# Self attention on one core: VectorE normalises the value products of the batch before ahead of the maxima of steps 0 and 2

**Profiler page.** The page is one execution under the profiler, slowest core; times in us unless marked ns, Lnnn a source line. Parts: engine busy times, 40 slices in busy tenths (PEclk is TensorE's granted clock), DMA queues, the critical chain, the costliest instruction groups (busy, mean ns, idle before and its releaser), DMA issues.

```text
span 1394.9 us, 21934 instructions
## 1 busy us (share of the span) xinstructions
PE 1112.3 (80%) x6263; PEld 721.6 (52%) x6273; DVE 928.9 (67%) x2496; ACT 625.3 (45%) x1947; POOL 316.6 (23%) x400
## 2 busy tenths in 40 slices
PE   3675455478989867899999999999999999734590
PEld 2453222356666643465656656556665666523580
DVE  4578998758788865867758676685776856134252
ACT  1444445445555524556445454554446545121230
POOL 1211111013112222313213131231312311013334
PEclk9856777889999989999999999999999999955696
DMA  9300000012211200000000000000000000150455
GB/s 339 138 0 31 0 0 0 1 47 80 58 45 45 60 1 1 1 1 1 1 1 1 2 0 0 0 1 1 0 0 0 0 1 1 46 195 35 124 123 141
DMA packets 42528, 53.15 MB, mean 38 GB/s; under 512 B 4049, under 2 KB 34641, under 8 KB 42193
## 3 DMA queue, kind: packets, MB, share of 16 engines
q1 hardware_dynamic: 36560, 43.90, 9.7%
q10 hardware_dynamic: 4352, 4.20, 1.5%
q0 software_dynamic: 1536, 4.20, 1.0%
HBM read 35.50 MB, written 16.78 MB: 37 GB/s over the span
## 4 chain that ended last, share of the span: by engine, by line
PE 43%; issue 8%; DVE 4%; ACT 3%; POOL 1%; DMA 1%; SPq 1%; ACTq 0%; DVEq 0%; POOLq 0%
PE PS L1376 38%; PE PS L1698 2%; PE PS L1680 2%; ACT arena L1240 1%; POOL arena L1077 1%; ACT arena L1249 1%; DVE early L851 1%; DVE arena L675 1%; DVE arena L711 1%; DVE arena L699 0%; SPq L930 0%; ACT arena L1360 0%; ACTq L1351 0%; PE PS L1859 0%; PE PS L1555 0%
## 5 line engine op out<-in xcount | busy, mean ns | idle before, releaser
L1376 PE MATMUL PS<-EW,arena 128*64 (+4 forms) x896 | 174.1, 333 | 18.9 <-DVE small L699 9.0
L1376 PEld LDWEIGHTS PS<-EW,arena 128*128 128x128 f32 (+1 forms) x896 | 125.2, 158 | 62.2 <-issue 41.2
L1376 PE MATMUL PS<-early,arena 128*32 128x256 f32 (+5 forms) x792 | 110.6, 382 | 52.5 <-DVE early L562 23.7
L1376 PE MATMUL PS<-wq,EW 128*128 128x512 f32 x256 | 127.2, 620 | 6.8 <-DVE arena L675 6.6
L1026 POOL TENSOR_SCALAR small<-small 128x4 f32<-128x4 f32 x64 | 27.5, 429 | 450.2 <-ACT mask L1233 373.5
L699 DVE CUSTOM_DVE_ANT_0 arena<-PS,kmask 128x128 f32<-128x128 f32 (+3 forms) x256 | 91.3, 383 | 52.0 <-PE PS L1376 47.7
L1249 ACT ACTIVATE arena<-arena,small 128x128 f32<-128x128 f32 (+3 forms) x256 | 119.4, 470 | 0.2
L1376 PE MATMUL PS<-wo,early 128*128 128x256 f32 x512 | 114.8, 382 | 0.8 <-ACT early L1263 0.8
L970 POOL TENSOR_SCALAR ve<-mv 128x2 f32<-128x2 f32 x48 | 10.6, 222 | 455.2 <-DVE mv L337 455.2
L1240 ACT ACTIVATE arena<-PS 128x512 f32<-128x512 f32 x64 | 38.3, 598 | 160.8 <-PE PS L1680 160.8
L1376 PEld LDWEIGHTS PS<-early,arena 128*32 128x32 f32 (+2 forms) x800 | 53.2, 124 | 102.1 <-issue 56.2
(11 more groups left out here) (230 smaller groups left out, 2360.1 us busy)
## 6 DMA issues: line engine op xcount, KB each, us to landing
EW<-in_masksT_dram SPq DMA_DIRECT2D x32, 256.0 KB, 3.6
results_dram<-EW SPq DMA_DIRECT2D x32, 128.0 KB, 3.4
EW<-results_dram SPq DMA_DIRECT2D x4, 1024.0 KB, 9.2
rows_dram<-cosT SPq DMA_DIRECT2D x1, 4096.0 KB, 19.1
arena<-rows_dram SPq DMA_DIRECT2D x16, 256.0 KB, 3.2
results_dram<-early ACTq DMA_DIRECT2D x16, 256.0 KB, 3.2
X<-in_x_dram SPq DMA_DIRECT2D x1, 2048.0 KB, 8.6
wq<-in_wq_dram SPq DMA_DIRECT2D x1, 2048.0 KB, 11.5
```

What stands on the lines that cost most here:

```text
L1376: return pe.matmul(dst, lhs, rhs, start=first, stop=last)
```

**Old kernel.**

| | us |
|---|---|
| median of three runs | 1396.89 (1394.26 to 1398.59) |
| the profiled execution | 1396.69 |
| its span in the trace | 1394.9 |
| PE busy | 1112.3 (80%) |
| VectorE (DVE) busy | 928.9 (67%) |
| ScalarE (ACT) busy | 625.3 (45%) |
| reciprocals of L559, 16 of 1748 ns | 28.0 |
| normalising products of L562, 16 of 424 ns | 6.8 |

**Reference program.**

```python
def _L1_attn_ref(x, W_in, b_in, W_out, b_out):
    N_HEADS = 16
    B, S, D = x.shape
    H = N_HEADS
    Dh = D // H
    qkv = x @ W_in + b_in
    q, k, v = jnp.split(qkv, 3, axis=-1)
    ...
    q, k, v = (heads(q), heads(k), heads(v))
    scores = jnp.einsum('bhsd,bhtd->bhst', q, k)
    if CAUSAL:
        mask = jnp.triu(jnp.ones((S, S), dtype=bool), 1)
        scores = jnp.where(mask, -jnp.inf, scores)
    scores = scores / jnp.sqrt(jnp.asarray(Dh, dtype=scores.dtype))
    probs = jax.nn.softmax(scores, axis=-1)
    out = jnp.einsum('bhst,bhtd->bhsd', probs, v)
    out = out.transpose(0, 2, 1, 3).reshape(B, S, D)
    return out @ W_out + b_out
...
x = x + _L0_ffn_ref(_layernorm(x, axis=-1), ...)
x = x + _L1_attn_ref(_layernorm(x, axis=-1), L1_attn_W_in, L1_attn_b_in, L1_attn_W_out, L1_attn_b_out)
x = x + _L1_xattn_ref(_layernorm(x, axis=-1), ctx_2048, ...)
```

**Modification.** In steps 0 and 2 VectorE does `self_normalise` as the first thing of the step, ahead of the statistics of the layer norm (step 0) and of the maxima of the step's scores. Before, it followed the maxima. No work is added or removed, and the programs of the other engines stay as they were.

```diff
@@ -622,6 +622,8 @@
                 more = nxt[0] == SELF
                 for i in range(4):
                     u = 4 * b + i
+                    if i % 2 == 0 and former:
+                        self_normalise(b - 1, i // 2)
                     if i == 0:
                         ln_stats(*nxt)
                     dve.wait_ge(d_s, u + 1)
@@ -631,15 +633,10 @@
                                                  negate=True)
                     last.then_inc(d_nm, 1)
                     if i == 0:
-                        if former:
-                            self_normalise(b - 1, 0)
                         self_values(b, par)
                         ln_apply(*nxt)
-                    if i == 2:
-                        if former:
-                            self_normalise(b - 1, 1)
-                        if more:
-                            self_keys(nxt[1], 1 - par)
+                    if i == 2 and more:
+                        self_keys(nxt[1], 1 - par)
                     if i == 3 and former:
                         self_finish(b - 1)
                     if i >= 1 or former:
```

**Forecast.** Self attention steps were taken as bound by TensorE's own work or the 6.21 us scores-to-next-scores loop. Terms +0.95 -0.17 -0.2 gave +0.6 us a batch, about +4 us over seven batches: 1401 us, range 1396 to 1406.

**Effect.** The edit cost 0.54% of the run time.

The changed kernel took 1405.02 us (median of seven runs, 1401.38 to 1407.38) where the kernel before took 1396.89 us (seven runs, 1393.89 to 1399.51). The ratio is 1.0054, with a 95% interval of 1.0035 to 1.0074: slower by some 7.5 us. The profiled execution has a span of 1399.6 us, 4.7 us more than before. In these two executions all of it lies in the self attention: from the first scores of batch 0 to those of the last step of batch 7 it took 211.60 us before (286.35 to 497.95) and 216.30 us after (284.91 to 501.21); the rest adds up to 1183.3 us in both, 1.4 us less ahead of the stage and 1.4 us more behind it. The rest is not that steady everywhere: over the eight executions that were traced it ran from 1180.8 to 1186.9 us, so a total of one trace is good to a few us only, while the length of a step repeats to some 0.03 us.

The account below looks back on a forecast made before the run.

Parts of the forecast that it names:

- Step 0: Self attention: VectorE has only 0.31 us idle, maxima start near 424.55 instead of 422.73; about 0.95 us lost a batch.
- the clock: TensorE in self attention: the prediction said only that longer TensorE gaps could add time; no size given.
- The two chains: Self attention step: TensorE's own work ending in value products, against the 6.21 us loop scores, maxima, exponentials, next scores.
- Step 2: Self attention: 4.12 us VectorE idle, maxima begin 0.68 us later, next scores 0.15 to 0.2 us earlier; -0.17 in the sum.
- Step 1: Self attention: VectorE's earlier copies may return 0.2 us a batch.
- The sum of a batch: Self attention: +0.95 -0.17 -0.2 = +0.6 us a batch, over seven batches about +4 us.
- The rival: Self attention loop has more slack: fourteen 1.10 us waits vanish, 15 us, giving 1381.5 us; faster by over 0.3%: 0.08.

**Why the prediction was right, and which terms were off.**

**The main cause.** The self attention goes over eight batches of four steps, 0 to 3, each for four heads; in steps 0 and 2 VectorE normalises finished value products, before the change behind the maxima of the step's scores and now ahead of them. The change made the kernel slower, 1405.02 us against 1396.89 us, because in step 0 it put 2.13 us of normalising between the arrival of the scores and their maxima, on a loop that allows little delay: the next step's scores are written into the banks that the exponentials read, so scores, maxima, exponentials and next scores follow each other. Step 0 grew from 7.06 to 8.03 us. With only step 0 reordered the kernel took 1406.13 us, ratio 1.0067 (1.0054 to 1.0080); with only step 2 reordered it took 1393.76 us, ratio 0.9985 (0.9975 to 0.9995). Taking the layer norm's statistics out from before the maxima made step 0 1.02 us shorter in the new order and left it at 7.06 us in the old one. Added up over the steps, the longer loop gives 3.3 us of the measured 7.5; the rest also comes with step 0 and is treated under the clock below.

**The two chains were read rightly.** The prediction set a loop of 6.21 us, taken from a step whose scores had waited for ScalarE, against the 7.05 us of steps 0 and 2, in which TensorE's value products wait 1.10 us for the normalising. In the steps without a clock drop, scores to maxima is 1.62 us where no other work stands between them, and maxima to next scores is 4.6 us where the scores wait for ScalarE. A step's length is thus these 4.6 us plus the time until the maxima start, unless TensorE's own work is longer.

**Step 0: forecast +0.95 us, measured +0.97.** The maxima had 0.31 us of slack there and the normalising needs 2.13, so they start 3.43 us after the scores instead of 1.62, and 3.43 + 4.60 is the 8.03 us. The freed wait of 1.10 us could give nothing, since TensorE's work, without it about 6 us, was no longer what the step waited for.

**Step 2: forecast -0.17 us, measured -0.19.** VectorE's 4.12 us of idle time looked like room for all of it, but what it has to wait for, the last value product of the step before, ends only as the scores begin. So 0.65 us of the normalising still delayed the maxima.

**Step 1: forecast -0.2 us, measured -0.34.** This term was undersized. VectorE's copies, for which the next transposes on TensorE wait, come earlier relative to the scores: the first copy starts 0.44 us after the scores of step 1 instead of 0.79 us. The sum of a batch was therefore +0.44 us and not +0.6; batch 1, where step 0 grew by 1.27 us, made up for part of it with +0.71 us. Over all batches the order's share is 3.3 us, where "about +4" was forecast.

**What was named and not priced: the clock.** The prediction said only that longer gaps of TensorE could add. The new order lets TensorE idle 2.07 us before the scores of step 1 (2.75 us in batch 1). In the traces of kernels with step 0 reordered and the gap unfilled, 18 such gaps of 2.06 us or more stand in the steps of the self attention in all, and behind 4 of them the granted clock was at its lower level: one step of 7.99 us instead of 6.62 in each of the two executions of the changed kernel that were traced, two such steps costing 2.7 and 1.4 us with step 0 reordered alone. None of the kernels whose gaps were 1.73 us or less shows one. With 1.3 us of extra TensorE work in the gap no step was disturbed in the one trace, and the kernel took 1399.05 us instead of 1402.34 us, ratio to before 1.0019 (1.0011 to 1.0028) instead of 1.0041 (1.0028 to 1.0054).

The 1.0019 are 2.7 us, about the order's 3.3 us alone. The remaining 2 to 4 us of the measured loss are most likely the clock, but that is argued and not shown: a trace shows one drop, worth 1.4 us, and both traced executions of the changed kernel were the fastest of their series. The slower ones would need three to five drops of that size each, and none of them was traced. Their mean granted clock fits, 0.888 to 0.890 in the four executions of 1405 to 1407 us against 0.891 to 0.893 in the three of 1401 to 1403 us, but it doesn't say in which stage the clock was lower. The sum should have carried a price for this: 1401 us was given and 1405.02 us came. That the range of 1396 to 1406 us still held it, by 1 us, was the width of the range and not a term of the sum, and in that respect luck.

**The rival failed.** Had there been slack on the loop, both waits of the value products for the normalising, 1.10 us each, would have vanished without cost and given 1381.5 us. Both vanished, and each came back as a wait for ScalarE, of 2.07 us and of 0.90 us.

**What to carry to other kernels.**

An idle engine ahead of an instruction is room for other work only from the moment at which that work's own inputs are there, so compare the arrival times and not the length of the idle time; and sort an engine's work by which result the longest loop waits for, not by which consumer shows a wait. Move one position at a time: here one half of the change gained 0.15% and the other lost 0.67%. If an order opens a new gap of about 2 us on TensorE, add a price for the clock to the sum: here 4 of 18 such gaps were followed by a drop that cost 1.4 us, once 2.7 us.

**What the runs showed of the hardware.**

The clock fell behind gaps of 2.06 to 2.75 us on TensorE, but only behind 4 of the 18 in the steps of the self attention: in the changed kernel once in each of two traces, in batch 4 the one time and in batch 2 the other. Behind gaps of up to 1.78 us it did not fall from batch 1 on, in any of the eight traces. The Trainium skill, "TensorE: Matmul & The Clock Gate", section "What's actually happening", states that the clock has two levels, full and half, set by how busy TensorE has been of late, and that the gate's timing is not tied to the start of the kernel. The trace agrees: the granted clock reads 0.50 in the 4 us from 324 to 328 us with step 0 reordered alone, and the batch that is hit differs from execution to execution.

VectorE's layer norm application (L351, two instructions of 128x256) took 1.79 us in most batches of the kernel before, 2.71 us after the change and 0.88 us in the old order without statistics. GpSimd's four products for the experts begin when the layer norm's reciprocal deviations are ready and last some 5 us; after the change they run from 427.69 to 432.76 us, over all of it:

```profile
427.69 5.07 POOL L997 TENSOR_TENSOR EW<-EW,ew 128x512 bf16<-128x512 f32 x4
...
428.92 2.71 DVE L351 TENSOR_SCALAR XN<-X,mv,rstd 128x256 f32 x2
```

In the old order without statistics VectorE starts it at 424.09 us and GpSimd's products run from 419.53 to 424.50 us, so they overlap by 0.4 us:

```profile
424.09 0.88 DVE L351 TENSOR_SCALAR XN<-X,mv,rstd 128x256 f32 x2
```

Being covered is not all that counts, though: in the new order without statistics the application runs from 422.01 to 423.71 us, wholly under GpSimd's products (420.89 to 426.06 us), and takes 1.70 us.

```profile
422.01 1.70 DVE L351 TENSOR_SCALAR XN<-X,mv,rstd 128x256 f32 x2
```

The Trainium skill, "SBUF — State Buffer", section "Who interferes with whom", gives a pair of ports that VectorE and GpSimd share as an exclusive lock, which a `tensor_scalar` between SBUF tensors can take and a GpSimd instruction needs; 0.88 us almost without overlap and 1.70 to 2.71 us with it agree with such a lock, though no run here took GpSimd's products away. After the change the 2.71 us cost the path nothing: the maxima of step 1 still waited 0.17 us for their scores, and step 1 takes the same 6.62 us with an application of 0.88, 1.70 or 2.71 us.
